# Attention over 200 keys per user: the first weight transfer cut in two, the keys behind it regrouped

## The chip, the cores and the metric

The kernel runs on the 8 cores of one Trainium2 chip. Each core works on its own 128 of the 1024 users and no core talks to another. The metric is the device time of the slowest core in microseconds, as the median of several runs.

## What is computed

For each user there are one query vector and 200 key vectors of 128 numbers, and a mask. A small network scores each key, a masked softmax turns the scores into weights, and the output is the weighted sum of the keys. Everything is float32.

```python
att_in = jnp.concatenate([qe, keys, qe - keys, qe * keys], axis=-1)   # qe: the query, broadcast
h = jax.nn.relu(att_in @ W1 + b1)            # W1: 512 x 256
h = jax.nn.relu(h @ W2 + b2)                 # W2: 256 x 128
scores = (h @ W3 + b3)[..., 0]
scores = jnp.where(mask_bool, scores, -10000.0)
probs = jax.nn.softmax(scores, axis=-1) * mask_bool
probs = probs / max(probs.sum(), 1e-12)      # 0 where the sum is 0
user_interest = jnp.einsum('bn,bnd->bd', probs, keys)
```

## The kernel before

Two users form a pair, so a core has 64 pairs of 400 keys. W1 has four blocks of 128 rows: for the query (w1_q), the key (w1_k), the difference (w1_diff) and the product (w1_prod). The concatenation is never built. For each user VectorE makes a weight matrix of its own, w1_prod times the query plus (w1_k - w1_diff), in `weights` (L541), and TensorE multiplies it with the keys (`layer1`, L721). What the query alone contributes, (w1_q + w1_diff) times the query, is computed once for all users ahead of the loop by `bias_product` (L707), four matmuls of 128 columns, which the profile shows as eight records; ScalarE adds b1 to it (L431) and uses it as the bias of the first activation (L444).

All orders are written out by hand, one program for each engine. The loop runs over steps t. In step t TensorE does layer 1 of pair t-2, then layer 2 of pair t-5 (L743, six matmuls on halves that are split into a high and a low part), and after each group of 8 pairs (4 in the last two) the scores of the group (L759). Layer 1 has two banks, so the layer 1 of pair 2 waits for ScalarE's activation of pair 0, and the one of pair 3 for that of pair 1. Layer 2 of pair 0 comes behind layer 1 of pair 3. The softmax of a group follows on VectorE and ScalarE; its weights go to DRAM and come back spread over all partitions (`spread_by_dma`, L353 and L364), and VectorE sums the weighted keys (L625).

TensorE's program begins with `keep_warm`, eight matmuls on a cleared tile (sixteen records, L700), then `bias_product`, which waits for the whole of `first_sb`, then the loop.

`first_sb` holds w1_q, w1_k, w1_diff, w1_prod and the queries, 576 KB in one transfer with one semaphore. `second_sb` holds W2, b1 and b2, 129.5 KB. The keys come in 19 chunks: four of one pair (200 KB each) and fifteen of four pairs (800 KB each), all of which stay in SBUF. SyncE's queue (SP) issues, in this order: `first_sb`, `second_sb`, the keys of pairs 1 to 3, b3, w3, the mask of group 0, and then chunks 4 to 18 (`CHUNKS_BEFORE_SPREADS` = 19) with the masks of groups 1 and 2 among them. After those it serves the groups: the spread of a group and the mask of a later one. The keys of pair 0 alone are issued by ScalarE's queue at the very beginning (L421).

Of the kernel before, what the change touches and what calls it, by code (L numbers as in the profile page):

```python
# [27 lines left out]
P = 128  # L28
# [5 lines left out]
GROUPS = (8, 8, 8, 8, 8, 8, 8, 4, 4)  # L34
# [44 lines left out]
MASK_BUFS = 3  # L79
# [3 lines left out]
SPREAD_PARTS = 4  # L83

CHUNKS = (1, 1, 1, 1) + (4,) * 15
FIRST_CHUNKS = 4


CHUNKS_BEFORE_SPREADS = 19
CHUNKS_PER_SPREAD = 2  # L90


def target_attention_kernel(nc, keys_t, mask, first, second, w3, b3, out):
    n_users = out.shape[1]
    N_PAIRS, W = mask.shape
    N_KEYS = W // 2
    ROW = W + 2
    H1 = (first.shape[1] - n_users) // 4
    HALVES = H1 // P
# [50 lines left out]
    with ExitStack() as ctx:  # L150
        def sb(name, shape, dt=F32):
            return ctx.enter_context(nc.sbuf_tensor(name, shape, dt))

        def psum(name, shape):
            return ctx.enter_context(nc.psum_tensor(name, shape, F32))

        def sem(name):
            return ctx.enter_context(nc.semaphore(name))
# [3 lines left out]
        first_sb = sb("first_sb", [P, 4 * H1 + n_users])  # L162
        w1_q, w1_k, w1_diff, w1_prod = (first_sb[:, n * H1:(n + 1) * H1] for n in range(4))
        queries = first_sb[:, 4 * H1:]
# [13 lines left out]
        biases = sb("biases", [P, HALVES, n_users])  # L178


        keys = sb("keys", [P, N_PAIRS, W])
# [24 lines left out]
        layer2_ps = psum("layer2_ps", [P, LAYER2_BUFS, 512])  # L206
        score_ps = psum("score_ps", [P, SCORE_BUFS, 512])

        first_loaded = sem("first_loaded")
        second_loaded = sem("second_loaded")  # L210
        b3_loaded = sem("b3_loaded")
        w3_loaded = sem("w3_loaded")
        keys_loaded = [sem(f"keys_loaded{c}") for c in range(len(CHUNKS))]
# [119 lines left out]
        @block.sync  # L333
        def _(sp):
            def load_keys(c):
                a, b = CHUNK_START[c], CHUNK_START[c] + CHUNKS[c]
                sp.dma_start(keys[:, a:b].rearrange("p a b -> p (a b)"), keys_t[:, a * W:b * W]
                             ).then_inc(keys_loaded[c], 16)

            def load_mask(g):  # L340
                m = g % MASK_BUFS

                wait(sp, kept_done, g - MASK_BUFS + 1)
                for q in range(QUADRANTS):
                    sp.dma_start(mask_int[QUADRANT * q:QUADRANT * q + GROUPS[g] // QUADRANTS, m], rows_of(mask, g, q)
                                 ).then_inc(mask_loaded[m], 16)

            def spread_by_dma(g):
                s = g % SPREAD_BUFS

                sp.wait_ge(inverse_done, g + 1)
                for q in range(QUADRANTS):
                    sp.dma_start(rows_of(kept_dram, g, q),  # L353
                                 kept[QUADRANT * q:QUADRANT * q + GROUPS[g] // QUADRANTS, g % 2]
                                 ).then_inc(kept_written, 16)

                sp.wait_ge(kept_written, 16 * QUADRANTS * (g + 1))

                wait(sp, normalised, g - SPREAD_BUFS + 1)
                n = GROUPS[g] // SPREAD_PARTS  # L360
                for part in range(SPREAD_PARTS):
                    first_pair = GROUP_START[g] + part * n
                    row = kept_dram[first_pair:first_pair + n].rearrange("(o a) n -> o (a n)", o=1)
                    sp.dma_start(spread[:, s, part * n * ROW:(part + 1) * n * ROW], row.to_broadcast([P, n * ROW])  # L364
                                 ).then_inc(spread_loaded[s][part], 16)

            sp.dma_start(first_sb[:], first).then_inc(first_loaded, 16)
            sp.dma_start(second_sb[:], second).then_inc(second_loaded, 16)
            for c in range(1, FIRST_CHUNKS):
                load_keys(c)  # L370
            sp.dma_start(b3_sb[:], b3.to_broadcast([P, 1])).then_inc(b3_loaded, 16)

            sp.wait_ge(window_cleared, 1)
            sp.dma_start(w3_window[:, MOST_ROWS - 1:MOST_ROWS], w3).then_inc(w3_loaded, 16)

            sp.wait_ge(masks_cleared, 1)
            load_mask(0)
            for c in range(FIRST_CHUNKS, CHUNKS_BEFORE_SPREADS):
                load_keys(c)
                if 0 < c - FIRST_CHUNKS + 1 < MASK_BUFS:  # L380
                    load_mask(c - FIRST_CHUNKS + 1)
            for g in range(N_GROUPS):
                if g < FIRST_BY_PE:
                    spread_by_dma(g)

                first_chunk = CHUNKS_BEFORE_SPREADS + g * CHUNKS_PER_SPREAD
                for c in range(first_chunk, min(first_chunk + CHUNKS_PER_SPREAD, len(CHUNKS))):
                    load_keys(c)
                if g + MASK_BUFS < N_GROUPS:
                    load_mask(g + MASK_BUFS)  # L390

            sp.wait_ge(normalised, FIRST_BY_PE - 1)
            sp.dma_start(out[:, 0:2 * EARLY_PAIRS], pooled[:, 0:2 * EARLY_PAIRS]).then_inc(out_stored, 16)
            sp.wait_ge(normalised, N_GROUPS)
            sp.dma_start(out[:, 2 * EARLY_PAIRS:], pooled[:, 2 * EARLY_PAIRS:]).then_inc(out_stored, 16)

            sp.wait_ge(out_stored, 16 * 2)
# [20 lines left out]

        @block.scalar
        def _(act):  # L420
            act.dma_start(keys[:, 0:CHUNKS[0]].rearrange("p a b -> p (a b)"), keys_t[:, 0:CHUNKS[0] * W]  # L421
                          ).then_inc(keys_loaded[0], 16)

            act.wait_ge(window_cleared, 1)
            nc.scalar.activation(first_exp[:], w3_window[:, MOST_ROWS:MOST_ROWS + 1], ACT.Exp)

# [1 line left out]
            act.wait_ge(second_loaded, 16)  # L428
            act.wait_ge(bias_product_done, 1)
            for h in range(HALVES):  # L430
                nc.scalar.activation(biases[:, h], layer2_ps[:, 0, h * n_users:(h + 1) * n_users],  # L431
                                     ACT.Identity, bias=b1_sb[:, h:h + 1]).then_inc(bias_done, 1)
            act.wait_ge(bias_done, HALVES)

# [69 lines left out]
        def _(dve):  # L504
            nc.vector.memset(hidden2[:, 0, 0:P], 0.0).then_inc(warm_operand_ready, 1)
            nc.vector.memset(w3_window[:], 0.0).then_inc(window_cleared, 1)

            dve.wait_ge(first_loaded, 16)
            nc.vector.tensor_tensor(key_weights[:], w1_k, w1_diff, ALU.subtract).then_inc(key_weights_ready, 1)

            dve.wait_ge(key_weights_ready, 1)
# [130 lines left out]
            for t in range(STEPS):  # L642
                for pair in pairs_at(t, 0):
                    weights(pair)
                if t == 1:
                    split_w2()
                if t == 2:
                    find_masked_score()
                if t == GROUPS[0]:
                    make_first_rows()  # L650
                for g in groups_at(t, LAG_HIDE):
                    hide_masked(g)
# [43 lines left out]
        def _(pe):  # L696
# [4 lines left out]

            def bias_product():

                pe.wait_ge(first_loaded, 16)
                for h in range(HALVES):
                    for w in (w1_q, w1_diff):
                        last = nc.tensor.matmul(layer2_ps[:, 0, h * n_users:(h + 1) * n_users],  # L707
                                                w[:, h * P:(h + 1) * P], queries, start=w is w1_q, stop=w is w1_diff)
                last.then_inc(bias_product_done, 1)

            def layer1(pair):
# [98 lines left out]
            for _ in range(WARM_SPREAD):  # L810
                nc.tensor.matmul(layer2_ps[:, 0], w2_high[:, 0], hidden1_high[:, 0].rearrange("p h n -> p (h n)")[:, 0:512],
                                 start=True, stop=True)
# [36 lines left out]
```

## Time and profile before

| | us |
|---|---|
| median of 3 runs | 195.27 (195.22 to 196.15) |
| the profiled run, slowest core | 196.0 |
| span of its slowest core (5), first to last instruction | 193.7 |
| spans of the eight cores | 189.1 to 193.7 |
| TensorE busy on core 5 | 183.5 (95%) |
| VectorE busy | 175.3 (90%) |
| ScalarE busy | 170.7 (88%) |
| share of the DMA engines' time used by SP's queue | 44.1% |

The page cuts the span into 40 slices and gives the busy share of each engine and the granted TensorE clock in each. The chain of work that ended last is followed back from the last instruction. Timelines give the start and the length of each instruction or merged group; "idle before" names the event that ended the wait. "To landing" is the time from the issue of a transfer to its semaphore. The profiled run took 196.0 us, 2.3 us more than its longest span.

### The profile page before, as it was taken

What the parts mean: (1) busy time and instruction counts of PE and PEld (TensorE: products, weight loads), DVE (VectorE), ACT (ScalarE), POOL (GpSimd) and SP (SyncE); (2) the same over time, 40 slices, a digit from 0 to 9 for tenths busy, and PEclk for the clock granted to TensorE, in tenths of its full rate; (3) what the DMA queues carried; (4) which work ended last, traced back from release to release, by engine and by line L of the source; (5) the groups of instructions that cost most, each with busy time, mean ns of one, the idle gap of its engine ahead of it and who ended that gap; (6) DMA issues with size and microseconds to landing.
All of it is one profiled execution on the core that took longest, in us unless ns stands there. A gap on an engine that the chain in (4) does not pass through costs nothing.

```text
span 193.7 us, 3687 instructions; the slowest of 8 cores (189.1 to 193.7 us)
## 1 busy us (share of the span) xinstructions
PE 183.5 (95%) x1077; PEld 168.5 (87%) x1077; DVE 175.3 (90%) x536; ACT 170.7 (88%) x433; POOL 7.8 (4%) x12
## 2 busy tenths in 40 slices
PE   7399999999999999999999999999999999999970
PEld 7398999979998899979997999979998999798430
DVE  0358999998999999999999999999999999988695
ACT  3049999968999799999999999999999999999585
POOL 2000000000000000000000000000000000000173
PEclk9999999999999999999999999999999999999997
DMA  6779999999083007600460029200750084004900
GB/s 136 171 221 303 343 344 333 323 338 325 40 197 149 0 3 107 242 0 1 76 268 3 2 17 237 98 0 3 135 208 5 3 179 165 0 0 31 323 2 3
DMA packets 7891, 25.84 MB, mean 133 GB/s; under 512 B 1480, under 2 KB 2240, under 8 KB 7872
## 3 DMA queue, kind: packets, MB, share of 16 engines
q1 hardware_dynamic: 7728, 25.41, 44.1%
q10 hardware_dynamic: 144, 0.20, 0.6%
q8 instruction: 8, 0.13, 0.3%
q14 instruction: 11, 0.09, 0.2%
HBM read 25.46 MB, written 0.16 MB: 132 GB/s over the span
## 4 chain that ended last, share of the span: by engine, by line
PE 88%; DMA 4%; POOL 3%; ACT 1%; DVE 1%; issue 1%; POOLq 0%; ACTq 0%; DVEq 0%
PE layer_ps L721 46%; PE layer_ps L743 35%; PE score_ps L759 6%; DMA first_sb<-first 4%; POOL spread L406 3%; PE layer_ps L707 1%; ACT hidden L444 1%; DVE spread L625 1%; POOLq L150 0%; ACT spread L467 0%; DVE kept L599 0%; ACT exps L477 0%; DVE pooled L640 0%; DVE kept L613 0%; ACTq L150 0%
## 5 line engine op out<-in xcount | busy, mean ns | idle before, releaser
L444 ACT ACTIVATE hidden<-layer_ps,biases 128x200 f32<-128x200 f32 x256 | 94.7, 526 | 8.1 <-PE layer_ps L721 7.8
L721 PE MATMUL layer_ps<-keys,user_weights 128*128 128x200 f32 x512 | 99.6, 339 | 0.2 <-ACT hidden L444 0.2
L721 PEld LDWEIGHTS layer_ps<-keys,user_weights 128*128 128x128 f32 x512 | 90.1, 193 | 5.1 <-issue 4.4
L558 DVE TENSOR_TENSOR hidden_low<-hidden,hidden_high 128x800 fp32r<-128x800 f32 x62 | 61.3, 988 | 1.9 <-ACT hidden_high L453 1.6
L453 ACT CAST hidden_high<-hidden 128x800 fp32r<-128x800 f32 x61 | 59.8, 980 | 0.6
L541 DVE SCALAR_TENSOR_TENSOR user_weights<-first_sb,key_weights 128x256 f32<-128x256 f32 x128 | 56.0, 480 | 0.0
L743 PE MATMUL layer_ps<-hidden_high,w_high 128*128 128x400 f32 x124 | 51.5, 415 | 0.0
L743 PE MATMUL layer_ps<-hidden_low,w_high 128*128 128x400 f32 x124 | 42.8, 345 | 0.0
L743 PE MATMUL layer_ps<-hidden_high,w_low 128*128 128x400 f32 x124 | 42.7, 344 | 0.0
L459 ACT ACTIVATE hidden<-layer_ps,second_sb 128x400 f32<-128x400 f32 x48 | 35.6, 742 | 1.5 <-PE layer_ps L743 1.5
L625 DVE SCALAR_TENSOR_TENSOR spread<-keys,spread 128x200 f32<-128x200 f32 x98 | 31.7, 363 | 0.0
L743 PEld LDWEIGHTS layer_ps<-hidden_high,w_high 128*128 128x128 f32 x124 | 23.4, 189 | 0.7 <-issue 0.7
L743 PEld LDWEIGHTS layer_ps<-hidden_high,w_low 128*128 128x128 f32 x124 | 23.5, 189 | 0.0
L743 PEld LDWEIGHTS layer_ps<-hidden_low,w_high 128*128 128x128 f32 x124 | 23.3, 188 | 0.0
L406 POOL TENSOR_TENSOR spread<-spread,keys 128x400 f32<-128x400 f32 x7 | 6.5, 953 | 182.4 <-DVE spread L625 181.4
L759 PE MATMUL score_ps<-hidden,w_window 128*32 128x400 f32 x128 | 12.6, 506 | 0.0
L567 DVE TENSOR_SCALAR hidden<-layer_ps,second_sb 128x400 f32<-128x400 f32 x16 | 10.1, 632 | 1.2 <-PE layer_ps L743 0.8
L625 DVE DVE_READ_ACCUMULATOR spread<-keys,spread 128x1 f32 x98 | 8.2, 84 | 0.0
L759 PEld LDWEIGHTS score_ps<-hidden,w_window 128*32 128x32 f32 x128 | 3.2, 109 | 5.6 <-issue 5.6
L477 ACT ACTIVATE exps<-score_ps,minus_top 128x200 f32<-128x200 f32 x18 | 7.7, 448 | 0.0
L599 DVE SCALAR_TENSOR_TENSOR kept<-mask_int,exps 128x200 f32<-128x200 int32 x18 | 6.2, 375 | 1.6 <-ACT exps L477 1.6
L431 ACT ACTIVATE biases<-layer_ps,second_sb 128x128 f32<-128x128 f32 x2 | 0.6, 366 | 7.5 <-PE layer_ps L707 7.5
(45 smaller groups left out, 69.4 us busy)
## 6 DMA issues: line engine op xcount, KB each, us to landing
keys<-keys_t SPq DMA_DIRECT2D x15, 800.0 KB, 20.8
spread<-kept_dram SPq DMA_DIRECT2D x28, 402.0 KB, 6.0
keys<-keys_t SPq DMA_DIRECT2D x3, 200.0 KB, 8.9
first_sb<-first SPq DMA_DIRECT2D x1, 576.0 KB, 7.2
mask_int<-mask SPq DMA_DIRECT2D x28, 3.1 KB
kept_dram<-kept SPq DMA_DIRECT2D x28, 3.1 KB
keys<-keys_t ACTq DMA_DIRECT2D x1, 200.0 KB, 7.3
second_sb<-second SPq DMA_DIRECT2D x1, 129.5 KB, 7.7
```

What stands on the lines that cost most here:

```text
L406: nc.gpsimd.tensor_tensor(spread_of(pair), spread_of(pair), keys[:, pair], ALU.mult).then_inc(products_done, 1)
L444: last = nc.scalar.activation(hidden1[:, b, h, users(s)], layer1_ps[:, ps, h, users(s)], ACT.Relu, bias=biases[:, h, user:user + 1])
L453: nc.scalar.copy(hidden1_high[:, b], hidden1[:, pair % HIDDEN1_BUFS]).then_inc(high1_by_act, 1)
L459: nc.scalar.activation(hidden2[:, pair % HIDDEN2_BUFS], layer2_ps[:, pair % LAYER2_BUFS, 0:W], ACT.Relu, bias=b2_sb[:, 0:1]).then_inc(hidd ...
L477: nc.scalar.activation(exps[:, g % EXPS_BUFS, s], score_ps[:, g % SCORE_BUFS, users(s)], ACT.Exp, bias=minus_top[:, g % 2, s:s + 1], accum ...
L541: last = nc.vector.scalar_tensor_tensor(out=user_weights[:, b, s], in0=w1_prod, scalar=queries[:, user:user + 1], in1=key_weights[:], op0= ...
L558: nc.vector.tensor_tensor(hidden1_low[:, b], hidden1[:, pair % HIDDEN1_BUFS], hidden1_high[:, b].bitcast(F32), ALU.subtract).then_inc(low1 ...
L567: nc.vector.tensor_scalar(hidden2[:, b], layer2_ps[:, pair % LAYER2_BUFS, 0:W], b2_sb[:, 0:1], 0.0, ALU.add, ALU.max).then_inc(hidden2_by_ ...
L625: last = nc.vector.scalar_tensor_tensor(out=weights_of_keys[:, users(s)], in0=keys[:, pair, users(s)], scalar=1.0, in1=weights_of_keys[:, ...
L721: last = nc.tensor.matmul(layer1_ps[:, ps, h, users(s)], user_weights[:, b, s, h * P:(h + 1) * P], keys[:, pair, users(s)], start=True, st ...
L743: last = nc.tensor.matmul(layer2_ps[:, ps, 0:W], w[:, h], x[:, h], start=(n == 0), stop=(n == len(parts) - 1))
L759: last = nc.tensor.matmul(score_ps[QUADRANT * q:QUADRANT * (q + 1), g % SCORE_BUFS, 0:W], w3_window[:, MOST_ROWS - 1 - row:MOST_ROWS - 1 - ...
```

## The change

`first_sb` is loaded by two transfers with a semaphore each. The first carries everything but w1_q (448 KB: w1_k, w1_diff, w1_prod and the queries), the second w1_q (128 KB). The keys of pair 0 move from ScalarE's queue to SP's, between the two. SP's order is now: the 448 KB, keys of pair 0, w1_q, `second_sb`, keys of pairs 1 and 2; then SP waits for the 448 KB, and goes on with the keys of pair 3, chunk 4 (now one of the `FIRST_CHUNKS`), b3, w3, and chunks 5 to 10, with the masks of groups 0 to 2 behind chunks 5, 6 and 7. Chunks 11 to 18 follow two at a time behind the spreads of groups 0 to 3. `bias_product` does its w1_diff half when the 448 KB are there and its w1_q half when w1_q is there, each half of H1 in a bank of its own. VectorE's b3 step (`find_masked_score`) moves from step 2 to step 8. `WARM_HEAD` stays at 8.

```diff
 CHUNKS = (1, 1, 1, 1) + (4,) * 15
-FIRST_CHUNKS = 4
-CHUNKS_BEFORE_SPREADS = 19
+FIRST_CHUNKS = 5
+CHUNKS_BEFORE_SPREADS = 11
 CHUNKS_PER_SPREAD = 2
...
-            sp.dma_start(first_sb[:], first).then_inc(first_loaded, 16)
+            sp.dma_start(first_sb[:, H1:], first[:, H1:]).then_inc(weights1_loaded, 16)
+            load_keys(0)
+            sp.dma_start(first_sb[:, 0:H1], first[:, 0:H1]).then_inc(query_weights_loaded, 16)
             sp.dma_start(second_sb[:], second).then_inc(second_loaded, 16)
-            for c in range(1, FIRST_CHUNKS):
-                load_keys(c)
+            load_keys(1)
+            load_keys(2)
+
+            sp.wait_ge(weights1_loaded, 16)
+            load_keys(3)
+            load_keys(4)
             sp.dma_start(b3_sb[:], b3.to_broadcast([P, 1])).then_inc(b3_loaded, 16)
...
             sp.wait_ge(masks_cleared, 1)
-            load_mask(0)
             for c in range(FIRST_CHUNKS, CHUNKS_BEFORE_SPREADS):
                 load_keys(c)
-                if 0 < c - FIRST_CHUNKS + 1 < MASK_BUFS:
-                    load_mask(c - FIRST_CHUNKS + 1)
+                if c - FIRST_CHUNKS < MASK_BUFS:
+                    load_mask(c - FIRST_CHUNKS)
...
         @block.scalar
         def _(act):
-            act.dma_start(keys[:, 0:CHUNKS[0]].rearrange("p a b -> p (a b)"), keys_t[:, 0:CHUNKS[0] * W]
-                          ).then_inc(keys_loaded[0], 16)
...
-                nc.scalar.activation(biases[:, h], layer2_ps[:, 0, h * n_users:(h + 1) * n_users],
+                nc.scalar.activation(biases[:, h], layer2_ps[:, h, 0:n_users],
...
-            dve.wait_ge(first_loaded, 16)
+            dve.wait_ge(weights1_loaded, 16)
             nc.vector.tensor_tensor(key_weights[:], w1_k, w1_diff, ALU.subtract).then_inc(key_weights_ready, 1)
...
-                if t == 2:
+                if t == GROUPS[0]:
                     find_masked_score()
-                if t == GROUPS[0]:
                     make_first_rows()
...
-                pe.wait_ge(first_loaded, 16)
-                for h in range(HALVES):
-                    for w in (w1_q, w1_diff):
-                        last = nc.tensor.matmul(layer2_ps[:, 0, h * n_users:(h + 1) * n_users],
-                                                w[:, h * P:(h + 1) * P], queries, start=w is w1_q, stop=w is w1_diff)
+                pe.wait_ge(weights1_loaded, 16)
+                for w in (w1_diff, w1_q):
+                    if w is w1_q:
+                        pe.wait_ge(query_weights_loaded, 16)
+                    for h in range(HALVES):
+                        last = nc.tensor.matmul(layer2_ps[:, h, 0:n_users], w[:, h * P:(h + 1) * P], queries,
+                                                start=w is w1_diff, stop=w is w1_q)
                 last.then_inc(bias_product_done, 1)
```

## Rows read from the trace of the kernel before

**Rows 1.** Spans of the cores: us from first to last instruction, mean granted clock.
```profile
core 1: 189.1 us, clock 0.991
...
core 5: 193.7 us, clock 0.994
core 6: 192.3 us, clock 0.981
```

**Rows 2.** The page of core 5: the chain that ended last, by engine.
```profile
PE 88%; DMA 4%; POOL 3%; ACT 1%; DVE 1%; issue 1%; POOLq 0%; ACTq 0%; DVEq 0%
```

**Rows 3.** The same chain in order of time: start us, us, what; its first piece.
```profile
0.74 7.16 DMA first_sb<-first
```

**Rows 4.** Timeline of core 5, 0 to 18 us: start, us, engine, line, tiles, count.
```profile
0.74 0.40 ACTq L421 DMA_DIRECT2D keys<-keys_t  x1
...
3.95 1.09 SPq L374 DMA_DIRECT2D w_window<-w  x1
...
7.95 2.08 PE L707 MATMUL layer_ps<-first_sb 128*128 128x128 f32 x8 [3.11 <-DMA first_sb<-first]
8.39 1.67 DVE L541 SCALAR_TENSOR_TENSOR user_weights<-first_sb,key_weights 128x256 f32<-128x256 f32 x4
...
9.81 6.34 PE L721 MATMUL layer_ps<-keys,user_weights 128*128 128x200 f32 x24
...
10.12 0.63 ACT L431 ACTIVATE biases<-layer_ps,second_sb 128x128 f32<-128x128 f32 x2 [7.46 <-PE layer_ps L707]
...
17.66 0.49 PE L743 MATMUL layer_ps<-hidden_high,w_high 128*128 128x400 f32 x1
```

**Rows 5.** TensorE's timeline of core 1 (first three) and of core 6 (last three).
```profile
5.67 1.16 PE L707 MATMUL layer_ps<-first_sb 128*128 128x128 f32 x8 [0.83 <-DMA first_sb<-first]
7.14 2.94 PE L721 MATMUL layer_ps<-keys,user_weights 128*128 128x200 f32 x16 [0.31 <-DMA keys<-keys_t]
...
12.99 0.48 PE L743 MATMUL layer_ps<-hidden_high,w_high 128*128 128x400 f32 x1
...
1.05 3.54 PE L700 MATMUL layer_ps<-hidden 128*128 128x128 f32 x16 [1.05 <-DVE hidden L505]
7.64 2.08 PE L707 MATMUL layer_ps<-first_sb 128*128 128x128 f32 x8 [3.05 <-DMA first_sb<-first]
...
16.04 0.48 PE L743 MATMUL layer_ps<-hidden_high,w_high 128*128 128x400 f32 x1
```

**Rows 6.** DMA issues of core 5: count, KB each, median us from issue to landing.
```profile
keys<-keys_t SPq DMA_DIRECT2D x3, 200.0 KB, 8.9
first_sb<-first SPq DMA_DIRECT2D x1, 576.0 KB, 7.2
...
keys<-keys_t ACTq DMA_DIRECT2D x1, 200.0 KB, 7.3
second_sb<-second SPq DMA_DIRECT2D x1, 129.5 KB, 7.7
```

**Rows 7.** Busy us by stretch: PE, PEld, DVE, ACT, POOL, clock, DMA share, GB/s; last: core 6.
```profile
4.00:5.00 1.00, 0.84 (x4) 0.54 (x3) 0.00 (x0) 0.00 (x0) 0.00 (x0) 1.00 1.54 293
5.00:6.00 1.00, 0.00 (x0) 0.00 (x0) 0.00 (x0) 0.00 (x0) 0.00 (x0) 1.00 0.40 51
...
30.00:40.00 10.00, 10.00 (x59) 10.00 (x58) 10.00 (x19) 9.20 (x21) 0.00 (x0) 1.00 0.99 329
...
70.00:80.00 10.00, 10.00 (x59) 10.00 (x58) 9.99 (x32) 10.00 (x26) 0.00 (x0) 1.00 0.59 147
...
8.00:9.00 1.00, 1.00 (x6) 1.00 (x6) 0.96 (x4) 0.00 (x0) 0.00 (x0) 0.50 0.84 247
```

**Rows 8.** SP's timeline of core 5 from 11 us on.
```profile
11.57 15.51 SPq L337 DMA_DIRECT2D keys<-keys_t  x13
...
53.92 2.52 SPq L345 DMA_DIRECT2D mask_int<-mask  x4
```

**Rows 9.** Waits of core 5: us in total, times, longest.
```profile
DVE masked_score L524 <- DMA b_sb<-b: 1.9, 1, 1.9
```

More of the change, by code:

```diff
@@ L207, in target_attention_kernel @@
         score_ps = psum("score_ps", [P, SCORE_BUFS, 512])
-        first_loaded = sem("first_loaded")
+        weights1_loaded = sem("weights1_loaded")
+        query_weights_loaded = sem("query_weights_loaded")
         second_loaded = sem("second_loaded")
```

## The prediction, made before the changed kernel was run

> **What bounds the kernel now.** I began with the spans of the cores: they differ by 4.6 us, from 189.1 on core 1 to 193.7 on core 5 [rows 1], although all do the same work. The chain of core 5 is 88% TensorE with a piece of DMA at its head [rows 2]: the transfer of first_sb, 7.16 us [rows 3]. So I compared the head of the cores in the timelines. The first matmul of layer 2 (L743) starts at 17.66 on core 5 [rows 4], at 12.99 on core 1 and at 16.04 on core 6 [rows 5]. Subtracted from the spans, 193.7, 189.1 and 192.3, that leaves 176.0, 176.1 and 176.3; the other five cores give 176.0 to 176.1. From that point TensorE runs without a gap and nothing differs: 59 records in 30 to 40 us with the DMA engines 99% busy, and 59 in 70 to 80 with 59% [rows 7]. The time is therefore the start of layer 2 on the slowest core, plus 176.0, plus the 2.3 that the profiled run has around its span.
>
> The start of layer 2 on core 5 is made of three pieces [rows 4]: first_sb lands and TensorE starts the bias product at 7.95; its eight records take 2.08, so layer 1 starts at 9.81 (its first record overlaps the last of the product); four layer 1's with ScalarE's activations between them take 7.85, until 17.66. On core 1 the same pieces are 5.67, then 1.47, then 5.85 [rows 5]. The difference between the cores is partly the landing (2.3 us), partly the clock. Eight records take 1.16 on core 1 and 2.08 on cores 5 and 6 [rows 4, 5], and on core 6 the granted clock in that stretch reads 0.50 of full speed [rows 7]: this is the lower level, 1.2 GHz, after an idle of 3.05 us behind the warm-up matmuls, against 0.83 on core 1. (Core 5 reads 1.00 at its head, but with the durations of the lower level; I go by the durations.) The slowest core is one with a late landing and the lower clock for most of the first four layer 1's.
>
> **The change, part by part.** *The bias product.* Half of it, four of eight records, moves ahead of w1_q, into the time when TensorE is idle (3.11 us on core 5 [rows 4]). Four records are 1.04 at the lower clock (half of 2.08) and 0.58 at the higher (half of 1.16 [rows 5]). Which of the two is saved depends on when the clock rises. If it rises as much earlier as the work does, 1.04 goes. If it rises at the same moment as now, the work behind it gets 1.04 more at the lower level, and what remains is the price of the removed work at the higher one, 0.58. I take 0.58, since nothing else in the change gives the clock a reason to rise earlier on a core where the idle remains; w1_q still lands late (next term). Bounds 0.58 and 1.04. The second half of the product can't be hidden: w1_q is needed for it, and layer 1 stands behind it on TensorE.
>
> *When w1_q lands.* Ahead of w1_q and with it lie 448 + 200 + 128 = 776 KB, the same 776 KB (576 and 200 of the pair 0 keys) that now travel together, interleaved over two queues: they land at 0.74 + 7.16 = 7.90 and 0.74 + 7.3 = 8.04 [rows 3, 4, 6]. All of them now have to be in before w1_q counts as landed, so the nearest row is the keys' landing, 0.14 later than first_sb. The lower bound is a landing with no loss over the two queues and 0.14 earlier, the upper one the landing of second_sb, 1.17 + 7.7 = 8.87 (its issue follows first_sb's by 0.43), 0.97 later, since w1_q is a transfer of the same size, 128 against 129.5 KB, that also comes last. I take 0.2, near the keys' row, as the bytes are the same and only 128 short rows are added. At the lower clock this costs half of it by the reasoning above, 0.1.
>
> One rule of the DMA page speaks against cutting the transfer. The Trainium skill, "DMA: Bandwidth & Descriptors", section "Bandwidth", tabulates 341 GB/s for a 1 MB transfer but 138 GB/s for 64 KB and asks for 1 MiB or more in a batch. By an estimate from that page, w1_q at 138 GB/s would take 0.95 us where 293 GB/s gives 0.45; landing 0.5 later, the gain would fall to about 0.3. The sum does without it; what the row of second_sb shows is the upper bound above.
>
> *The 448 KB.* They travel alone until the pair 0 keys start behind them, so 448 instead of 776 KB are ahead of them. With the rate of core 5 (776 KB from about 2.2, when the first bytes flow, to 7.9) they land near 5.5, with the 293 GB/s of 4 to 5 us [rows 7] near 4.5. VectorE then makes key_weights and the weights of pairs 0 and 1, which now end at 8.39 + 1.67 = 10.06, 2.1 after TensorE's start [rows 4]. It will have finished by about 7.6, before w1_q is in, so this is off the path; on core 1, where layer 1 waited 0.31 for other work [rows 5], that goes too.
>
> *The biases.* ScalarE's 0.63 (L431) needs second_sb, behind the same bytes as now, so near 8.9, and the product, now at about 9.0. It ends at 9.6, and the first activation comes only after a layer 1, so nothing waits.
>
> *Pair 0 keys in SP's queue.* ScalarE saves 0.40 of issue [rows 4] in idle time: nothing. SP issues one more transfer there, 0.4, and w1_q, 0.4; the queue has filled by then, nothing.
>
> *SP's wait for the 448 KB.* Behind it on SP's queue lie the keys of pairs 3 and 4 to 7, b3, w3 and all masks. At the wait 448 + 200 + 128 + 129.5 + 400 = 1306 KB are in flight, at 200 to 290 GB/s enough until after 7 us, while the wait ends near 5. The keys of pair 3 are first used four layer 1's after the start, beyond 13; those of pair 4 after layer 2 of pair 0. Now b3, w3 and twelve small mask transfers stand partly ahead of chunk 4, later they stand behind it. Cost nothing; without that cover it would be the length of the wait.
>
> *b3 to step 8.* VectorE loses a wait of 1.9 [rows 9] that lies in slack before the first activation ends: nothing now, and no obstacle when the head gets shorter.
>
> *Chunks 11 to 18 behind the spreads.* SP issues them now in one run, until 27 us [rows 8]. The first pair of them (pairs 32 to 39) will follow the first spread, near 54 us, where the mask row stands now [rows 8]. Pair 32 is due at about 86 us or later: 59 records in 10 us at 14 records a pair are 2.4 us a pair [rows 7], and 28 pairs lie between pair 4, behind the first layer 2, and pair 32. Later chunks come with every group of 8 pairs, as they are used. The cover is over 30 us. The mask of a group waits for two chunks of 800 KB, about 5 us, and is not due for more than 20. TensorE's rate doesn't depend on DMA traffic [rows 7]. Nothing.
>
> **Sum.** For the profiled execution, 196.0 - 0.58 + 0.1 = 195.5. That run is 0.7 above the median of 195.27, a draw of late landing and clock. For the median 195.27 - 0.48 = 194.8.
>
> **The rivals.** *The stall moves away (faster).* From 5 to 6 us core 5 gets 51 GB/s, after 293 in the us before [rows 7], and all cores show such a dip. It falls about where the short rows of second_sb begin and where SP issues w3 (3.95 to 5.04 [rows 4]). If either causes it, it now comes behind w1_q, which lands about 0.9 earlier. Against it: the cores with an earlier landing have it at much the same time, so it may be the memory's own. The gain is 0.9 to 1.9 on layer 1's start, 0.5 to 1.0 more by the full-clock price, and where TensorE's idle shrinks to that of core 1 the clock is kept as there and gives back up to 7.85 - 5.85 = 2.0. Time 193.5 (193.0 to 194.2).
>
> *The cut costs what it gives (no change).* If w1_q lands 0.5 to 1.0 later than first_sb, as second_sb's row and the page's rule would have it, 0.1 to 0.3 of the gain is left, or none. Time 195.1 to 195.3. This is also the case in which the change doesn't do what it says: the half product is early but is not what is waited for.
>
> *A late w1_q and a later clock (slower).* TensorE now works for 1 us near 5, then idles again until w1_q. If w1_q lands later than 7.90 + 1.04 = 8.94 on the slowest core, layer 1 starts later than now, and unbroken work begins later, so that the clock can rise later too. The price of a rise missed is the difference between cores 5 and 6 from the product's start to layer 2: 9.71 against 8.40, 1.3 us. A landing 1.3 late (0.3 net) with half of that price gives 196.2. For it: all now goes through one queue in order. Against: that queue alone carries 329 GB/s later [rows 7], and core 5 already has almost all of the price.
>
> **Chances.** Forecast case (gain of 0.2 to 1.0) 0.43; the stall moves away 0.27; no change 0.22, of which the page's rule 0.1; slower 0.08. What a measurement of this kernel can tell from no change is about 0.5%, 1.0 us. Faster by more than that (below 194.3) is the stall case (0.27) and 0.09 of the forecast case, where the full 1.04 is saved: 0.36. Slower by more (above 196.2): half of the slower case and a little for an unlucky clock, 0.06. The same: 0.58. The range takes the forecast case with its bounds (0.58 and 1.04; w1_q from -0.14 to +0.97), the no-change case, and most of the stall case: 193.2 to 195.7.
>
> **What the profile will show.** The 448 KB should land between 4.3 and 5.8, followed at once by four records of L707 and key_weights. w1_q should land near 8.1 on the slowest core, and layer 1 start about 1 us behind it, without waiting for VectorE. The span less the start of L743 should stay at 176.0. No wait on keys should appear beyond pair 0, and none at pairs 32, 40, 48 and 56. The dip to 51 GB/s should stay between 5 and 6; if it is gone or later, the faster rival is right. The prediction is wrong if w1_q lands outside 7.7 to 8.9 on the late cores, if the clock of the slowest core rises together with the earlier work, or if 176.0 changes.

## The result, and the profile after

The changed kernel takes 194.04 us (median of 8 runs) against 195.68 us for the kernel before on the same chip (8 runs). The ratio is 0.9896, with a 95% interval of 0.9865 to 0.9927: about 1.0% or 2 us faster. The profiled runs are 194.67 (changed) and 196.0 (before). (In some executions one or more pairs of cores had a mean granted clock some 15% lower; the ratios leave such runs out, and "undisturbed" means without them.)

The cores of the changed kernel, to be read beside [rows 1]: us from first to last instruction, mean granted clock.

```profile
core 0: 189.3 us, clock 0.994
core 1: 190.7 us, clock 0.989
core 2: 191.0 us, clock 0.984
core 3: 191.6 us, clock 0.990
core 4: 189.0 us, clock 0.994
core 5: 189.6 us, clock 0.989
core 6: 191.9 us, clock 0.990
core 7: 190.6 us, clock 0.992
```

They now lie within 2.9 us of each other, where they lay within 4.6. TensorE's timeline of the slowest core, 6, answers to [rows 4]; L711 is the bias product, L725 layer 1, L747 layer 2:

```profile
1.06 3.78 PE L702 MATMUL layer_ps<-hidden 128*128 128x128 f32 x16 [1.06 <-DVE hidden L508]
4.63 1.06 PE L711 MATMUL layer_ps<-first_sb 128*128 128x128 f32 x4
7.34 1.22 PE L711 MATMUL layer_ps<-first_sb 128*128 128x128 f32 x4 [1.65 <-DMA first_sb<-first]
8.35 3.90 PE L725 MATMUL layer_ps<-keys,user_weights 128*128 128x200 f32 x16
12.52 2.94 PE L725 MATMUL layer_ps<-keys,user_weights 128*128 128x200 f32 x16 [0.27 <-ACT hidden L447]
15.16 0.49 PE L747 MATMUL layer_ps<-hidden_high,w_high 128*128 128x400 f32 x1
```

and of core 4, the fastest:

```profile
4.63 1.06 PE L711 MATMUL layer_ps<-first_sb 128*128 128x128 f32 x4
6.41 0.71 PE L711 MATMUL layer_ps<-first_sb 128*128 128x128 f32 x4 [0.72 <-DMA first_sb<-first]
6.96 6.30 PE L725 MATMUL layer_ps<-keys,user_weights 128*128 128x200 f32 x32
12.95 0.48 PE L747 MATMUL layer_ps<-hidden_high,w_high 128*128 128x400 f32 x1
```

The first half of the product follows the warm-up matmuls with no gap on both. The second takes 1.22 on core 6, the lower level of the clock, and 0.71 on core 4, the higher. The DMA issues of core 6 (KB each, us to landing), to be read beside [rows 6]:

```profile
spread<-kept_dram SPq DMA_DIRECT2D x28, 402.0 KB, 8.1
...
first_sb<-first SPq DMA_DIRECT2D x1, 448.0 KB, 3.2
...
second_sb<-second SPq DMA_DIRECT2D x1, 129.5 KB, 5.9
first_sb<-first SPq DMA_DIRECT2D x1, 128.0 KB, 5.7
```

and its bandwidth in GB/s, the last column, beside [rows 7]:

```profile
4.00:5.00 1.00, 1.00 (x6) 1.00 (x6) 0.96 (x3) 0.00 (x0) 0.00 (x0) 1.00 0.83 204
5.00:6.00 1.00, 0.69 (x4) 0.40 (x2) 1.00 (x3) 0.00 (x0) 0.00 (x0) 1.00 1.45 111
6.00:7.00 1.00, 0.00 (x0) 0.00 (x0) 0.09 (x1) 0.00 (x0) 0.00 (x0) 1.00 0.34 85
```

The 448 KB land 3.2 to 4.4 us after their issue on all eight cores, where the 576 KB took 4.9 to 7.2. The head of all cores, read from the timelines (us; "w" is TensorE's start on what needs w1_q, the whole product before, its second half after):

| core | 0 | 1 | 2 | 3 | 4 | 5 | 6 | 7 | mean | latest |
|---|---|---|---|---|---|---|---|---|---|---|
| before, w | 7.44 | 5.67 | 6.34 | 7.32 | 5.92 | 7.95 | 7.64 | 6.51 | 6.85 | 7.95 |
| before, layer 1 | 8.91 | 7.14 | 8.21 | 9.19 | 7.79 | 9.81 | 9.51 | 8.38 | 8.62 | 9.81 |
| before, layer 2 | 16.26 | 12.99 | 14.75 | 16.79 | 14.50 | 17.66 | 16.04 | 14.76 | 15.47 | 17.66 |
| after, w | 6.46 | 7.16 | 6.99 | 7.05 | 6.41 | 6.84 | 7.34 | 6.5 | 6.84 | 7.34 |
| after, layer 1 | 7.01 | 7.71 | 7.54 | 8.06 | 6.96 | 7.39 | 8.35 | 7.50 | 7.57 | 8.35 |
| after, layer 2 | 13.28 | 13.68 | 14.94 | 14.87 | 12.95 | 13.18 | 15.16 | 14.55 | 14.08 | 15.16 |

So w1_q lands no earlier on average, but no later than 7.34 on any core. Layer 1 starts 1.05 earlier on average, layer 2 1.39 earlier, 2.50 on the slowest core. From the slowest core of before (5) to the slowest of after (6), the 2.50 are three pieces: TensorE starts on w1_q 0.61 earlier, layer 1 follows it after 1.01 where it was 1.86 (0.85), and layer 2 follows layer 1 after 6.81 where it was 7.85 (1.04). On average over the cores they are 0.00, 1.05 and 0.34. The span gains less, 1.09 on average and 1.8 on the slowest. Span less start of layer 2 was 176.0 to 176.3; it is still 176.0 to 176.1 on cores 0, 2, 4 and 7, but 177.0, 176.7, 176.4 and 176.7 on cores 1, 3, 5 and 6. On those the chain that ended last passes through the last spread; on core 6, in order of time:

```profile
172.52 1.18 DMA kept_dram<-kept
...
174.10 8.13 DMA spread<-kept_dram
...
182.30 2.89 POOL spread L412 x3
```

The weights of group 6 land late, and GpSimd's products for ScalarE wait for them (2.9 us is GpSimd's work by the profile, which is rough on this engine).

### The profile page after: what moved, and what is told of

It is laid out like the page before. It is cut to its first block, busy times and chain, and to the rows that moved or that the text cites. A ratio compares the mean times of both kernels' runs of the same rounds, so it can differ in the third digit from the quotient of the medians.

```text
span 191.9 us, 3688 instructions; the slowest of 8 cores (189.0 to 191.9 us)
## 1 busy us (share of the span) xinstructions
PE 182.4 (95%) x1077; PEld 167.4 (87%) x1077; DVE 175.6 (91%) x536; ACT 170.2 (89%) x433; POOL 7.8 (4%) x12
## 4 chain that ended last, share of the span: by engine, by line
PE 82%; DMA 8%; POOL 2%; ACT 2%; issue 2%; SPq 1%; DVE 1%; POOLq 0%; ACTq 0%; DVEq 0%
PE layer_ps L725 44%; PE layer_ps L747 33%; PE score_ps L763 5%; DMA spread<-kept_dram 4%; DMA first_sb<-first 3%; POOL spread L412 2%; ACT hidden L447 1%; PE layer_ps L711 1%; DMA kept_dram<-kept 1%; POOLq L150 0%; SPq L354 0%; ACT spread L470 0%; DVE kept L602 0%; DVE spread L628 0%; ACT exps L480 0%
## 5 line engine op out<-in xcount | busy, mean ns | idle before, releaser
L725 PE MATMUL layer_ps<-keys,user_weights 128*128 128x200 f32 x512 | 98.5, 336 | 0.3 <-ACT hidden L447 0.3
L725 PEld LDWEIGHTS layer_ps<-keys,user_weights 128*128 128x128 f32 x512 | 89.0, 191 | 5.1 <-issue 4.5
L747 PE MATMUL layer_ps<-hidden_high,w_high 128*128 128x400 f32 x124 | 51.5, 415 | 0.0
L747 PE MATMUL layer_ps<-hidden_low,w_high 128*128 128x400 f32 x124 | 42.7, 345 | 0.0
L747 PE MATMUL layer_ps<-hidden_high,w_low 128*128 128x400 f32 x124 | 42.7, 344 | 0.0
L747 PEld LDWEIGHTS layer_ps<-hidden_high,w_high 128*128 128x128 f32 x124 | 23.4, 189 | 0.7 <-issue 0.7
L747 PEld LDWEIGHTS layer_ps<-hidden_high,w_low 128*128 128x128 f32 x124 | 23.5, 189 | 0.0
L747 PEld LDWEIGHTS layer_ps<-hidden_low,w_high 128*128 128x128 f32 x124 | 23.3, 188 | 0.0
L470 ACT ACTIVATE spread<-spread 128x200 f32<-128x200 f32 x14 | 5.0, 362 | 2.9 <-POOL spread L412 2.8
```

What stands on the lines that cost most here:

```text
L725: last = nc.tensor.matmul(layer1_ps[:, ps, h, users(s)], user_weights[:, b, s, h * P:(h + 1) * P], keys[:, pair, users(s)], start=True, st ...
L747: last = nc.tensor.matmul(layer2_ps[:, ps, 0:W], w[:, h], x[:, h], start=(n == 0), stop=(n == len(parts) - 1))
```

## The experiments

The experiments ran in three series, each on a chip of its own and with its own runs of the kernel before, and all ratios are to those. Where I give the mean of the slowest span, it is over all undisturbed runs: 192.8 for the kernel before in the first series (13 runs; e1 to e4), 193.3 in the second (18; e5 to e8), 193.1 in the third (8; e9 to e12), and 191.2 for the changed kernel (6), which was run apart from them. As the kernel before itself differs by 0.5 from series to series, spans of different series are compared by what they gain on it.

**e1, the later pacing alone.**

```diff
 # the kernel before
-CHUNKS_BEFORE_SPREADS = 19
+CHUNKS_BEFORE_SPREADS = 11
```

> The kernel before, with chunks 11 to 18 of the keys behind the spreads and nothing else of the change. Theory 'head' (the gain is all at the head): time as before, 195.7 within 0.4, start of layer 2 on the slowest core near 17. Rival 'pacing' (less key traffic beside the head and the spreads is a part of the gain): 0.5 us or more faster. On the spreads: if pacing is what makes them land later (8.1 us after issue in the changed kernel, 6.0 before), they land near 8 here; if it is the cores running in step, near 6 to 7 as before, since the head still scatters the cores by some 4 us.

Measured: 194.89, ratio 0.9973 (0.9952 to 0.9994). The slowest span is 192.6 on average against 192.8, the mean of all cores 191.07 against 191.13. The time is 0.5 us better by the ratio, clear of noise and below the 195.3 to 196.1 that "head" allowed, so in the time the rival has its 0.5. The head's theory holds for the spans only; the other 0.3 us lies outside them (2.3 where it is 2.6), and no row shows what it is. The spreads land after 5.6 to 7.2 us (medians of the cores), as before (5.6 to 7.6), not 8: pacing alone doesn't delay them. The profile is also a second look at the head of the kernel before: w at 5.28 to 7.51, layer 2 at 12.94 to 16.26.

**e2, the change without the later pacing.**

```diff
 # the changed kernel
-CHUNKS_BEFORE_SPREADS = 11
+CHUNKS_BEFORE_SPREADS = 19
```

> The changed kernel with all 19 chunks issued before the spreads, as before. Theory 'head': as the changed kernel, 194.0 within 0.4. Rival 'pacing': 0.5 us or more slower than the changed kernel. On the spreads: by pacing they land near 6 again and the spans fall by up to 0.7 on the cores where the span less the start of layer 2 is 176.7 or more; by cores in step they stay near 8.

Measured: 215.94, with two or four cores of each of its four runs at a clock of 0.85, so the time can't be read. The 20 undisturbed core spans can: their mean is 190.15, where it is 190.12 for the changed kernel (60 spans) and 191.11 for the kernel before in this series (108). In the spans pacing has no part. Core 7 of the profiled run still has 177.2 from layer 2 to the end. On what lies outside the spans, where e1 has its gain, e2 says nothing.

**e3, order without the cut.**

```diff
 # the changed kernel
-            sp.dma_start(first_sb[:, H1:], first[:, H1:]).then_inc(weights1_loaded, 16)
+            sp.dma_start(first_sb[:], first).then_inc(weights1_loaded, 16)
             load_keys(0)
-            sp.dma_start(first_sb[:, 0:H1], first[:, 0:H1]).then_inc(query_weights_loaded, 16)
...
-                    if w is w1_q:
-                        pe.wait_ge(query_weights_loaded, 16)
```

> The changed kernel, but the first transfer whole (576 KB, one semaphore), the keys of pair 0 behind it on the same queue; the bias product runs whole behind it. Order alone, without the cut. Theory 'order' (what gained is that transfers come one behind another and the first lands before the dip in bandwidth near 5.5 us): the 576 KB land near 4.8, the product fills the wait for the keys, layer 1 starts when the keys of pair 0 land, 6.2 to 7: time 193.8, as the changed kernel or up to 0.5 better. Rival 'half product' (the gain is the half product done early): layer 1 starts after 2.08 us of product and the gain of the changed kernel is lost by half or more, 195.0.

Measured: 193.49, ratio 0.9909 (0.9879 to 0.9939), slowest span 191.4. The 576 KB alone ahead of the keys do as well as the cut: they land 3.7 to 5.5 us after their issue, and the product runs largely while the keys are still on their way and VectorE makes the weights. Layer 1 starts at 6.18 to 7.78, on the latest core behind those weights. The slowest core is one on which the clock fell (core 5: layer 1, layer 2):

```profile
7.78 4.45 PE L721 MATMUL layer_ps<-keys,user_weights 128*128 128x200 f32 x16 [0.31 <-DVE user_weights L542]
...
15.08 0.49 PE L743 MATMUL layer_ps<-hidden_high,w_high 128*128 128x400 f32 x1
```

Sixteen records take 4.45 there, where they take 2.94 at the higher level ([rows 5], core 1). "Order" held, and the 195.0 of "half product" did not come: with this order the product need not be split.

**e4, w1_q ahead of the keys of pair 0.**

```diff
 # the changed kernel
-            load_keys(0)
             sp.dma_start(first_sb[:, 0:H1], first[:, 0:H1]).then_inc(query_weights_loaded, 16)
+            load_keys(0)
```

> The changed kernel with w1_q ahead of the keys of pair 0 instead of behind them, the same bytes ahead of layer 1. w1_q lands near 5.2, the second half of the product follows the first without a gap, and layer 1 waits for the keys alone. Theory 'order': layer 1 starts at the landing of 776 KB, 0.55 to 1.0 earlier than now since no product stands behind it: 193.2 to 193.6. Rival 'clock' (what sets the slow cores is when the clock rises, and this is fixed): 193.8 to 194.0, no better than the changed kernel.

Measured: 193.21, ratio 0.9897 (0.9862 to 0.9932), slowest span 190.8. Both halves of the product now run back to back, and on five of the eight cores layer 1 waits for the keys. The ratio is that of the changed kernel (0.9896), so the time doesn't tell them apart. Its slowest core again lost the clock (core 4; the keys' wait was 1.50 us):

```profile
7.29 7.81 PE L725 MATMUL layer_ps<-keys,user_weights 128*128 128x200 f32 x32 [1.50 <-DMA keys<-keys_t]
14.80 0.49 PE L747 MATMUL layer_ps<-hidden_high,w_high 128*128 128x400 f32 x1
```

7.51 from layer 1 to layer 2, against 5.89 on its core 3.

**e5, the cut without the order.**

```diff
 # the changed kernel: the keys of pair 0 back on ScalarE's queue
-            load_keys(0)
             sp.dma_start(first_sb[:, 0:H1], first[:, 0:H1]).then_inc(query_weights_loaded, 16)
...
         def _(act):
+            act.dma_start(keys[:, 0:CHUNKS[0]].rearrange("p a b -> p (a b)"), keys_t[:, 0:CHUNKS[0] * W]
+                          ).then_inc(keys_loaded[0], 16)
```

> The changed kernel with the keys of pair 0 back on ScalarE's queue, so that they travel beside the 448 KB and not behind them. Theory 'order' (the 448 KB land near 4 because they travel alone): they land near 5 to 5.5, some cores beyond the dip in bandwidth near 5.5 us and then at 6.5 to 7; w1_q then lands as before near 6.5 to 7.3, so that the slowest core loses 0 to 0.7: 194.0 to 194.7. Rival 'cut alone' (what gains is only the half product taken off the path, in whatever order the bytes come): 194.0, as the changed kernel.

Measured: 195.22, ratio 0.9968 (0.9948 to 0.9987), slowest span 192.6, worse than either expectation had it. Two thirds of the gain are lost. The DMA issues of core 4:

```profile
first_sb<-first SPq DMA_DIRECT2D x1, 448.0 KB, 6.6
...
keys<-keys_t ACTq DMA_DIRECT2D x1, 200.0 KB, 6.8
...
first_sb<-first SPq DMA_DIRECT2D x1, 128.0 KB, 6.5
```

With the keys beside them the 448 KB take 6.1 to 6.6 us on four cores (one of each pair) and 4.3 to 4.7 on the other four; sent alone they take 3.2 to 4.4 in the changed kernel (at most 5.0 in e12). On three of the four late cores both halves of the product then run behind the idle, as before:

```profile
7.38 2.08 PE L713 MATMUL layer_ps<-first_sb 128*128 128x128 f32 x8 [2.55 <-DMA first_sb<-first]
```

The cut alone hides nothing where the first piece lands with the second.

**e6, the order and the cut without the early half.**

```diff
 # the changed kernel
                 pe.wait_ge(weights1_loaded, 16)
+                pe.wait_ge(query_weights_loaded, 16)
                 for w in (w1_diff, w1_q):
-                    if w is w1_q:
-                        pe.wait_ge(query_weights_loaded, 16)
```

> The changed kernel, but TensorE does the whole bias product only when both transfers are there; all transfers as in the change. This is the change without its early half product. Theory 'half product': layer 1 starts 0.6 to 1.0 later behind the landing of w1_q (1.47 to 1.87 instead of 0.55 to 1.01), and as TensorE now idles 2 to 3 us as before, the clock rises later: 194.8 to 195.3. Rival 'order alone' (the gain is that all transfers land without late cores): 194.2 to 194.5, most of the gain kept.

Measured: 195.35, ratio 0.9966 (0.9947 to 0.9985), slowest span 192.8. Two thirds of the gain are lost here too, as "half product" had it. Core 5:

```profile
7.07 2.04 PE L710 MATMUL layer_ps<-first_sb 128*128 128x128 f32 x8 [2.24 <-DMA first_sb<-first]
8.91 6.33 PE L724 MATMUL layer_ps<-keys,user_weights 128*128 128x200 f32 x24
...
16.75 0.49 PE L746 MATMUL layer_ps<-hidden_high,w_high 128*128 128x400 f32 x1
```

Core 6 of the changed kernel starts on w1_q 0.27 later, and layer 1 and layer 2 yet start 0.56 and 1.59 earlier there. From w1_q to layer 1 the half product is worth 0.83, and from layer 1 to layer 2 the clock 1.03. On average over the cores the latter is 0.56 (7.07 against 6.51). By the ratio e5 and e6 each keep 0.3% of 1.0%, and that is no more than pacing alone has in e1 (0.27%), which both contain.

**e7, warm-up matmuls between the halves.**

```diff
 # the changed kernel
                     if w is w1_q:
+                        keep_warm(layer1_ps[:, 1, 1], 4)
                         pe.wait_ge(query_weights_loaded, 16)
```

> The changed kernel with four warm-up matmuls of 128 columns (eight records) between the two halves of the product, written to a bank not yet used; they fill the idle before w1_q (0.6 to 1.65 us). Theory 'clock' (the lower clock in the first four layer 1's is what is left on the slow cores, 0.8 to 1.6 us of layer 2's start): on the slow cores the time from layer 1's start to layer 2's falls from 6.8 or more to about 6: 193.0 to 193.5. Rival 'landing only': no gain, or 0.2 to 0.5 slower where the filler outlasts the wait.

Measured: ratio 0.9832 (0.9801 to 0.9863), undisturbed runs 192.4 to 192.7, slowest span 190.7. Core 2 (product, warm-ups, product, layer 1, layer 2):

```profile
4.63 1.20 PE L712 MATMUL layer_ps<-first_sb 128*128 128x128 f32 x4
5.62 1.81 PE L702 MATMUL layer_ps<-hidden 128*128 128x128 f32 x8
7.27 0.61 PE L712 MATMUL layer_ps<-first_sb 128*128 128x128 f32 x4
7.72 2.87 PE L726 MATMUL layer_ps<-keys,user_weights 128*128 128x200 f32 x16
...
13.50 0.49 PE L748 MATMUL layer_ps<-hidden_high,w_high 128*128 128x400 f32 x1
```

From layer 1 to layer 2 it is 5.78 to 6.39 on all eight cores; in the changed kernel 5.79 to 7.40. The intervals of its ratio and of the changed kernel's don't meet. The slowest span is 2.6 below the kernel before; of the time, another 0.7 is outside the spans (1.9 where it is 2.5). "Clock" held, and by more than its 193.0. What was won at the head is partly given back: core 2 has 177.2 from layer 2 to the end.

**e8, e4 with three warm-up matmuls behind the product.**

```diff
 # e4
             bias_product()
+            keep_warm(layer1_ps[:, 1, 1], 3)
```

> w1_q ahead of the keys of pair 0, and three warm-up matmuls between the bias product and layer 1. Theory 'clock': 192.7 to 193.0, better than the same without the warm-ups (193.2), as TensorE no longer idles before layer 1. Rival: the idle there is too short to matter (layer 1 starts 0.4 to 1 us behind the product), so the warm-ups only delay cores whose keys are there: 193.2 to 193.6.

Measured: 192.47, ratio 0.9828 (0.9801 to 0.9854), the best of all, as good as e7. All cores keep the clock (5.78 to 6.43 from layer 1 to layer 2). The slowest span is 190.6, 2.7 below the kernel before where e4 is 2.0 below it, and 0.7 more lies outside the spans (1.8 against 2.5). The latest core still waits for its keys behind the warm-ups:

```profile
7.93 2.97 PE L725 MATMUL layer_ps<-keys,user_weights 128*128 128x200 f32 x16 [0.85 <-DMA keys<-keys_t]
```

**e9, warm-up matmuls alone in the kernel before.**

```diff
 # the kernel before
-WARM_HEAD = 8
+WARM_HEAD = 14
```

> The kernel before with 14 warm-up matmuls in place of 8, all transfers as before. Theory 'clock counts for half' (the clock alone is a part of the changed kernel's gain, the early half product having raised it earlier): the idle before the product shrinks to 0 to 2.4 us, the clock rises earlier on the late cores and the time from the product's start to layer 2's falls from 8.4 to 9.7 towards 7.3 there: 194.3 to 195.0, 0.5 to 1.2 better than before. Rival 'landing sets all': 195.5 to 195.9, as before.

Measured: 193.77, ratio 0.9918 (0.9892 to 0.9945), slowest span 192.0 against 193.1. Core 1 has the same late landing as core 5 in [rows 4]:

```profile
1.05 5.20 PE L700 MATMUL layer_ps<-hidden 128*128 128x128 f32 x28 [1.05 <-DVE hidden L505]
8.03 1.16 PE L707 MATMUL layer_ps<-first_sb 128*128 128x128 f32 x8 [1.77 <-DMA first_sb<-first]
9.50 2.94 PE L721 MATMUL layer_ps<-keys,user_weights 128*128 128x200 f32 x16 [0.31 <-DVE user_weights L541]
...
15.79 0.45 PE L743 MATMUL layer_ps<-hidden_high,w_high 128*128 128x400 f32 x1
```

The product takes 1.16 where it took 2.08, and layer 2 starts at 15.79 where it started at 17.66, with TensorE's start on it 0.08 later. Not every late core is so lucky. The slowest, core 6, idles as long and has the lower level:

```profile
8.02 1.99 PE L707 MATMUL layer_ps<-first_sb 128*128 128x128 f32 x8 [1.84 <-DMA first_sb<-first]
...
16.45 0.49 PE L743 MATMUL layer_ps<-hidden_high,w_high 128*128 128x400 f32 x1
```

From layer 1 to layer 2 all cores take 5.78 to 6.66, on average 6.20, where they took 5.85 to 7.85, on average 6.85. One constant gives four fifths of what the whole change gives, better than I expected. But only 1.1 us of it is in the slowest span; the part outside the spans is 1.8 where it is 2.4.

**e10, e3 with 10 warm-up matmuls.**

```diff
 # e3
-WARM_HEAD = 8
+WARM_HEAD = 10
```

> The first transfer whole, the keys of pair 0 behind it, and 10 warm-up matmuls in place of 8. Without the two more: 193.5, with its slowest cores those where the clock fell or rose late (7.3 us from layer 1 to layer 2). Theory 'clock': 192.4 to 193.0, as good as w1_q ahead of the keys with warm-ups (192.5). Rival: the warm-ups run beyond the landing on the early cores and gain nothing on the late ones: 193.5.

Measured: 193.8, ratio 0.9889 (0.9847 to 0.9932), slowest span 190.8. The time is the rival's (193.5) and not the clock theory's (193.0). The spans say otherwise: they are 2.3 below the kernel before, where those of e3 are 1.4 below it, and the part outside them is 2.75, where it is 2.2 in e3. The slowest core of the profile has an idle of 1.09 behind the longer warm-up and still runs the product and the first four or so of the sixteen records of layer 1 at the lower level:

```profile
6.78 2.08 PE L707 MATMUL layer_ps<-first_sb 128*128 128x128 f32 x8 [1.09 <-DMA first_sb<-first]
8.65 3.73 PE L721 MATMUL layer_ps<-keys,user_weights 128*128 128x200 f32 x16
```

Whether two more warm-ups help stays open; on this core they don't reach to the landing and don't keep the clock.

**e11, all transfers later.**

```diff
 # the changed kernel
+            sp.wait_ge(masks_cleared, 1)
             sp.dma_start(first_sb[:, H1:], first[:, H1:]).then_inc(weights1_loaded, 16)
```

> The changed kernel with SP's first transfer issued only once GpSimd has cleared the masks, about 1.1 us later. What it measures is the dip in bandwidth near 5.5 us. If the dip belongs to the traffic (so long after the first bytes, or so many bytes in), it moves to about 6.6; if it belongs to the time since the program began, it stays at 5 to 6 and the 448 KB fall into it on some cores. Time 194.7 to 195.5.

Measured: 195.79 (one run), above the 194.7 to 195.5 expected. GB/s on core 0, last column:

```profile
5.00:6.00 1.00, 0.00 (x0) 0.00 (x0) 0.00 (x0) 0.00 (x0) 0.00 (x0) 1.00 1.09 264
6.00:7.00 1.00, 0.93 (x4) 0.93 (x4) 0.92 (x3) 0.00 (x0) 0.00 (x0) 1.00 0.73 73
```

The dip moved with the traffic, from 5 to 6 us to 6 to 7, on all cores (to 7 to 7.5 on core 1). It isn't tied to the time since the program began.

**e12, second_sb later.**

```diff
 # the changed kernel
-            sp.dma_start(second_sb[:], second).then_inc(second_loaded, 16)
             load_keys(1)
             load_keys(2)
             sp.wait_ge(weights1_loaded, 16)
             load_keys(3)
+            sp.dma_start(second_sb[:], second).then_inc(second_loaded, 16)
```

> The changed kernel with second_sb issued behind the keys of pair 3. If the short rows of second_sb (1,036 bytes) cause the dip in bandwidth near 5.5 us, as one rival of the prediction had it, the dip goes or moves to 7 us and w1_q lands up to 1 us earlier; if not, the dip stays and only second_sb lands later, near 8. Time 193.8 to 195.

Measured: 195.16 (one undisturbed run), just above what was expected. The dip stays (39 GB/s on core 0 from 5 to 6), so the short rows don't cause it. What is lost is at the biases; ScalarE on core 0:

```profile
10.42 0.63 ACT L434 ACTIVATE biases<-layer_ps,second_sb 128x128 f32<-128x128 f32 x2 [8.18 <-DMA second_sb<-second]
```

Layer 1 had started at 6.82, and its banks were not emptied before 11.08; layer 2 started at 15.25. The place of second_sb ahead of the keys of pairs 1 to 3 carries weight too.

## Why the prediction was right and where it was not

The forecast was 194.8 from 195.27, a gain of 0.48, "the same" at 0.58 against "faster" at 0.36. The direction and the range (193.2 to 195.7) held; the size did not. By the prediction's own border (1.0 us, below 194.3) the case that came is "faster", which had 0.36. The range held by little: it was drawn from 195.27, and the measured ratio on 195.27 is 193.2, its edge. All three signs by which the prediction called itself wrong are there: w1_q lands at 7.34 at the latest, outside 7.7 to 8.9; the clock of the slowest core rises earlier (the records of layer 1 take the 0.54 us of the lower level until about 13.5 on core 5 before and until about 10 on core 6 after, 0.33 behind that); and the 176.0 changed on four cores. The gain is 2.0 us by the ratio (1.4 to 2.6), about four times the sum, and beyond its upper bound of about 1.1 us.

- *What bounds the kernel: right.* The start of layer 2 plus 176.0 gives the spans of all cores before, and of half of them after. That the constant would stay was wrong on the other half (below).
- *The bias product: right in place, wrong in worth.* Layer 1 starts 0.55 to 1.01 after TensorE starts on w1_q, where it took 1.47 to 1.87. This is the failed step: "I take 0.58, since nothing else in the change gives the clock a reason to rise earlier". The half product itself is that reason. It stands directly behind the warm-up matmuls and cuts TensorE's idle from 3.11 us on the slowest core [rows 4] to 1.65; cores 0, 1, 4 and 5 reach the higher level by the second half of the product and need 5.8 to 6.3 from layer 1 to layer 2. From layer 1 to layer 2 the slowest core gained 1.04, a term the sum put at nothing, and from w1_q to layer 1 it gained 0.85, against the 0.58 taken for both. e6 prices the clock at 1.03 us between the cores with the latest layer 2 and at 0.56 on average, and e9, with transfers and product untouched, takes 1.1 us from the slowest span. I had seen this gain (core 1 against core 5, 2.0 us) and bound it to the rival in which the dip moves, as if only an earlier landing could shorten the idle.
- *The landing of w1_q: missed by its sign.* I took 0.2 later, with -0.14 to 0.97 as bounds. Its mean is the same as that of first_sb (6.84 against 6.85), but the latest core is 7.34, against 7.95 and, in the profile of e1, 7.51. The term of -0.1 was a gain of 0.2 to 0.6 on the slowest core. The estimate from the Trainium skill, "DMA: Bandwidth & Descriptors", section "Bandwidth" (0.95 us for these 128 KB, so 0.5 later), is not what the rows show: in e4, where w1_q directly follows the 448 KB, it lands 0.1 to 0.9 us behind them, 0.5 on average. The measurement decides.
- *The 448 KB: right in the main*, at 3.9 to 5.1 us where 4.3 to 5.8 was forecast. e5 shows that the order does it.
- *SP's wait, b3, the biases: right; pacing: right in the spans.* e1 and e2 put the spans within 0.2 and 0.1. But in time e1 is 0.5 us faster, a quarter of the whole gain, which the sum had at nothing. A wait of 0.28 us for the keys of pair 1 on core 0 was new, and the keys of pair 3 are due at the fourth layer 1, at 12.0 on that core and not beyond 13; they were there.
- *The rivals.* The stall case had the right time (193.5) by the wrong mechanism: the dip stays where the traffic puts it. The slower case had the right place, the clock behind a second idle, with the wrong sign: one core of eight (core 2, 7.40 from layer 1 to layer 2) paid it, but it had been reaching the higher level before the idle.
- *A cost not forecast.* Up to 0.9 us of the head's gain is given back in the last spread.

Shown is that, with the cut in place, both its order and its early half are needed: taking away either leaves 0.3% of 1.0%, what pacing alone has. Shown too is that the cut is not needed, since e3 has the gain with the order alone. At the head, the result section divides the 2.50 us of the slowest core; how the 1.0% of the time divides can't be said, as the parts don't add and some of it lies outside the spans.

## What to carry to other kernels

When cores that do the same work end at different times, find the point from which they agree, and look ahead of it only. Work moved into an idle stretch of TensorE saves its own time and may keep the clock up for what follows; price both, and try more warm-up matmuls first, since that costs one constant (six more gave 0.8% here, two more nothing clear). Before cutting a transfer, send it whole ahead of everything else: here that gave as much, and the cut without this order kept 0.3% of 1.0%.

## What the runs showed of the hardware

Some 3 to 4 us after the first bytes flow, the rate at which data land dips for about 1 us: 51 GB/s after 293 on core 5 [rows 7]. In the kernel before all eight cores have it, to 24 to 186 GB/s in the worst half microsecond. It moved by 1 us with the traffic (e11) and not with second_sb (e12); its cause is open.

In the kernels before, one core of each pair (0 and 1, 2 and 3, ...) has a late landing and its neighbour an early one (7.44 and 5.67, 7.95 and 5.92). The Trainium skill, "DMA: Bandwidth & Descriptors", section "Bandwidth", says that when both cores of a memory domain stream, each gets roughly half its bandwidth; the trace agrees roughly, with 215 and 263 GB/s on cores 0 and 1 from 2 to 5.5 us, 45% and 55%. The later core's landing then falls behind the dip.

In step, pairs meet again at the last spread. Over all profiles, where both cores of an undisturbed pair issue it within 0.8 us of each other by their own times, 21 of 25 pairs have a core with more than 176.3 us from layer 2 to the end; of the other 29 pairs two do. The medians from issue to landing of spreads are 6.4 to 8.1 us in the changed kernel and 5.6 to 7.6 before. No experiment forced the step, so this is a relation and not a shown cause.

The lower level of the clock need not come at once behind an idle. On core 2 of the changed kernel the second half of the product still takes 0.72 after 1.42 idle, and the granted clock reads 0.50 only from 8 us on, in layer 1; core 0 of the kernel before does the same (1.16 for the product after 2.60, then 0.50 from 9 to 12).

The part of the time outside the longest span went from 2.5 to 1.8 us with more warm-up matmuls (e7, e8, e9), but it is 2.75 in e10. No row shows why.
